# A float32 perceiver with two expert layers: the negated maxima move from a product of their own into free rows of the queries' low product, and the expert loop is staggered across its boundaries

**Trace summary.** One profiled execution on the slowest core, in us unless ns is written; L12 is line 12 of the kernel. 1 busy time (PEld: TensorE's weight loads), 2 busy tenths in 40 slices (PEclk: granted clock), 3 DMA queues, 4 the chain that ended last, 5 costly groups with the idle time before them and its releaser, 6 DMA issues.

```text
span 2166.9 us, 37407 instructions
## 1 busy us (share of the span) xinstructions
PE 1915.0 (88%) x12774; PEld 1418.8 (65%) x12886; DVE 1340.1 (62%) x2518; ACT 782.2 (36%) x1411; POOL 776.1 (36%) x544
## 2 busy tenths in 40 slices
PE   5999999999999999999999999866797699995872
PEld 3677777777777777777777777643534467773762
DVE  5676776776776776776667766658614655557104
ACT  3444444444444454454454454302210132221120
POOL 3435535445444544544454454216001000000461
PEclk9999999999999999999999999888898889997776
DMA  7011110111110110011111110110002000003574
GB/s 279 21 42 30 50 41 30 50 41 30 50 41 30 36 54 30 30 50 34 37 40 40 41 39 2 57 34 1 1 0 97 1 1 1 1 1 107 160 236 155
DMA packets 50617, 109.48 MB, mean 51 GB/s; under 512 B 8546, under 2 KB 24251, under 8 KB 49933
## 3 DMA queue, kind: packets, MB, share of 16 engines
q1 hardware_dynamic: 47500, 100.63, 14.2%
q0 software_dynamic: 3072, 8.26, 1.2%
HBM read 96.42 MB, written 12.58 MB: 50 GB/s over the span
## 4 chain that ended last, share of the span: by engine, by line
PE 71%; DVE 13%; issue 8%; ACT 3%; POOL 2%; DMA 2%; DVEq 0%; ACTq 0%; POOLq 0%; SPq 0%
PE psum L667 9%; PE psum L691 8%; PE psum L571 6%; PE psum L572 6%; PE psum L573 6%; PE psum L532 5%; PE psum L685 4%; PE psum L615 4%; PE psum L662 3%; PE psum L948 3%; DVE arena L1450 2%; PE psum L878 2%; PE psum L1090 2%; DVE keys_parts L1489 2%; POOL arena L2032 2%
## 5 line engine op out<-in xcount | busy, mean ns | idle before, releaser
L2018 POOL TENSOR_TENSOR arena<-arena 128x1024 f32<-128x1024 f32 x144 | 347.8, 2415 | 165.3 <-ACT arena L1197 164.7
L1450 DVE TENSOR_REDUCE arena<-psum 128x1 f32<-128x512 f32 x400 | 270.2, 687 | 152.6 <-PE psum L615 146.7
L667 PE MATMUL psum<-q_hi,keys_parts 128*128 128x256 f32 (+1 forms) x832 | 291.1, 374 | 0.0
L1197 ACT ACTIVATE arena<-psum 128x512 f32<-128x512 f32 (+1 forms) x416 | 240.4, 595 | 127.4 <-PE psum L667 102.2
L1184 ACT ACTIVATE arena<-arena 128x256 f32<-128x256 f32 (+1 forms) x209 | 87.3, 418 | 524.5 <-DVE arena L1507 524.5
L691 PE MATMUL psum<-arena 128*128 128x256 f32 (+1 forms) x832 | 235.2, 405 | 0.0
L667 PE MATMUL psum<-q_lo,keys_parts 128*128 128x256 f32 (+1 forms) x832 | 213.0, 278 | 0.0
L2007 POOL TENSOR_TENSOR arena<-arena 128x256 f32<-128x256 f32 (+1 forms) x176 | 130.0, 739 | 198.9 <-DVE arena L1512 198.6
L615 PE MATMUL psum<-keys_parts,q_max 128*128 128x512 f32 (+1 forms) x528 | 198.2, 406 | 3.0 <-DVE arena L1450 2.6
L1489 DVE TENSOR_TENSOR keys_parts<-arena,keys_parts 64x512 fp32r<-64x512 f32 (+1 forms) x272 | 155.2, 570 | 67.7 <-ACT keys_parts L1147 63.6
L571 PE MATMUL psum<-w_hi,ctx_hi 128*128 128x512 f32 (+1 forms) x418 | 187.2, 448 | 3.0 <-ACT keys_parts L1147 3.0
(11 more groups left out here) (283 smaller groups left out, 3508.2 us busy)
## 6 DMA issues: line engine op xcount, KB each, us to landing
arena<-in_ctxT SPq DMA_DIRECT2D x48, 512.0 KB, 4.4
arena<-in_ctx SPq DMA_DIRECT2D x48, 512.0 KB, 3.6
arena<-in_w_gu SPq DMA_DIRECT2D x16, 768.0 KB, 6.6
expert_rows<-zeros SPq DMA_DIRECT2D x8, 768.0 KB, 9.3
arena<-in_w_dn SPq DMA_DIRECT2D x16, 384.0 KB, 6.0
arena<-expert_rows SPq DMA_DIRECT2D x8, 768.0 KB, 5.5
arena<-in_w_q SPq DMA_DIRECT2D x1, 2048.0 KB, 8.1
arena<-in_w_o SPq DMA_DIRECT2D x1, 2048.0 KB, 14.6
```

What stands on the lines that cost most here:

```text
L667: mm = nc.tensor.matmul(sbank[0:n, c, g * 4 * S:(g + 1) * 4 * S], keys_parts[:, 2 * c + g, t * P:t * P + n], part[:, 2 * c + g].rearrange( ...
L1197: nc.scalar.activation(PT[t % 2][0:n, c], sbank[0:n, c], ACT.Exp).then_inc(s["exp_done"], 1)
L1450: ins = nc.vector.tensor_reduce(maxq[:, u:u + 1, q], bank[:, 0:n], AX, ALU.max)
L2018: nc.gpsimd.tensor_tensor(accP[0:n], accP[0:n], PT[t % 2][0:n], ALU.add).then_inc(s["acc_done"], 1)
```

**Starting point.**

- time, median of three: 2175.77 us
- the profiled execution's own time: 2168.67 us
- its span in the trace: 2166.9 us
- granted TensorE clock, mean: 0.923
- TensorE busy: 1915.0 us (88%)
- TensorE weight loads: 1418.8 us (65%)
- VectorE busy: 1340.1 us (62%)
- ScalarE busy: 782.2 us (36%)
- GpSimd busy: 776.1 us (36%)
- chain that ended last, by engine: PE 71%, DVE 13%, issue 8%, ACT 3%, POOL 2%, DMA 2%

**Computes.**

```python
def xattn(query, key_value, Wq, bq, Wk, bk, Wv, bv, Wo, bo):      # 16 heads of 16
    Q = query @ Wq.T + bq
    K = key_value @ Wk.T + bk
    V = key_value @ Wv.T + bv
    ...
    scores = jnp.einsum('bhsd,bhtd->bhst', Q, K) * scale
    attn = jax.nn.softmax(scores, axis=-1)
    ctx = jnp.einsum('bhst,bhtd->bhsd', attn, V)
    ...
    return ctx @ Wo.T + bo

def moe(x, gate_w, gate_up_proj, down_proj, shared...):            # 64 experts, 6 a token, I = 96
    scores = jax.nn.softmax(xf @ gate_w.T, axis=-1)
    topk_w, topk_idx = jax.lax.top_k(scores, K)
    ...
    gx = xp[buf_tok]                                               # 64 slots for each expert
    gu = jnp.einsum('ech,ehi->eci', gx, gate_up_proj)
    g, u = jnp.split(gu, 2, axis=-1)
    hid = jax.nn.silu(g) * u
    eo = jnp.einsum('eci,eih->ech', hid, down_proj) * buf_w[..., None]
    routed = ... .at[buf_tok].add(eo)
    return routed + shared
```

**Change tried.** The product with ones is dropped. In its place the queries' low product carries the maxima: its moving operand `q_lo` has the queries' low part in partitions 0 to 63 and the negated maxima in 64 to 79 (for the first eight tiles) and 96 to 111 (for the other five), and its stationary operand is a new buffer `keys_max`, which has the keys' high part in partitions 0 to 63, copied there by DMA from `keys_parts` for each chunk of 512 columns, and constants 0 or 1 in 64 to 127. The low-by-low term of the scores is so left out. Buffers that the new one displaces (rows, w_o0, w_r1, w_s1, w_sd1, the source of the zeros that clear the expert rows in DRAM) are loaded or written after the loop, in its place. The expert loop is turned so that each turn starts with the second next group's transpose, and the first and last steps are peeled off; gathers are issued one group earlier. In the routing two products move from VectorE to GpSimd and a reduction becomes three additions. At the end, all eight tiles have a buffer, and three of them are weighted by ScalarE and added by GpSimd.

```diff
-ARENA = 35072
+ARENA = 33024
 SUMS = CT - 1
 PHASE = 8
 SUMP = CT - 2
+MAX_AT = (64, 96)
...
-W1A = KC * H1 * HD1 + KVH1 * KC * 2 * HD1 + H1 * D
+W1A = KC * H1 * HD1 + H1 * D
...
+            keys_max = loop_only.enter_context(nc.sbuf_tensor("keys_max", [P, HQ, TP], F32R))
+        after_loop = sb("after_loop", [P, HQ * TP])
+        at_rows = d["rows"].shape[0]
+        at_r1 = at_rows + KVH1 * KC * 2 * HD1
+        at_s1 = at_r1 + KC * E1
+        at_sd1 = at_s1 + KC * 2 * SI1
+        rows = after_loop[:, 0:at_rows]
+        w_kv1 = after_loop[:, at_rows:at_r1].rearrange("p (h c e) -> p h c e", h=KVH1, c=KC)
+        w_r1 = after_loop[:, at_r1:at_s1].rearrange("p (c e) -> p c e", c=KC)
+        w_s1 = after_loop[:, at_s1:at_sd1].rearrange("p (c e) -> p c e", c=KC)
+        w_sd1 = after_loop[0:I1, at_sd1:at_sd1 + SI1 // I1 * D].rearrange("p (c e) -> p c e", c=SI1 // I1)
+        at_o0 = at_sd1 + SI1 // I1 * D
+        w_o0 = after_loop[:, at_o0:at_o0 + KC * D].rearrange("p (c e) -> p c e", c=KC)
+        no_rows = after_loop[:, at_o0 + KC * D:at_o0 + KC * D + D]
...
-                    if t == PHASE:
-                        pe.wait_ge(s["mdiag_ready"], 1 + 2 * b + 2)
                     if t == 0:
-                        pe.wait_ge(s["mdiag_ready"], 1 + 2 * b + 1)
                         pe.wait_ge(s["q_ready"], 1 + b + 1)
-                        pe.wait_ge(s["ql_ready"], 1 + b + 1)
+                    if t % 4 == 0:
+                        pe.wait_ge(km2_ready[t // 4], 32 * (b + 1))
                     n = tile_rows(t)
+                    used = MAX_AT[1] if t < PHASE else P
                     for c in range(KC):
 
                         pe.wait_ge(s["exp_done"], 1 + 2 * CT * b + (2 * t - 1 + c if t else 0))
-                        nc.tensor.matmul(sbank[0:n, c], ones_bf[:, 0:n],
-                                         mdiag[t // PHASE][:, 4 * c:4 * c + 4, :].rearrange("p a b -> p (a b)"), start=True, stop=False,
-                                         skip_group_check=True)
                         for g in range(2):
-                            for part in (q_hi, q_lo):
-                                mm = nc.tensor.matmul(sbank[0:n, c, g * 4 * S:(g + 1) * 4 * S], keys_parts[:, 2 * c + g, t * P:t * P + n],
-                                                      part[:, 2 * c + g].rearrange("p h q -> p (h q)"), start=False, stop=(part is q_lo),
-                                                      skip_group_check=True)
+                            nc.tensor.matmul(sbank[0:n, c, g * 4 * S:(g + 1) * 4 * S], keys_parts[:, 2 * c + g, t * P:t * P + n],
+                                             q_hi[:, 2 * c + g].rearrange("p h q -> p (h q)"), start=(g == 0), stop=False,
+                                             skip_group_check=True)
+                        if c == 0 and t == 0:
+                            pe.wait_ge(s["ql_ready"], 1 + b + 1)
+                            pe.wait_ge(s["mdiag_ready"], 1 + 2 * b + 1)
+                        if c == 0 and t == PHASE:
+                            pe.wait_ge(s["mdiag_ready"], 1 + 2 * b + 2)
+                        for g in range(2):
+                            mm = nc.tensor.matmul(sbank[0:n, c, g * 4 * S:(g + 1) * 4 * S], keys_max[0:used, 2 * c + g, t * P:t * P + n],
+                                                  q_lo[0:used, 2 * c + g].rearrange("p h q -> p (h q)"), start=False, stop=True,
+                                                  skip_group_check=True)
                         mm.then_inc(s["st_filled"], 1)
...
-            with pe.Fori(0, NG // RING) as it:
-                def slots_to_features(r):
-                    n = RING * it + r
-                    pe.wait_ge(gx_loaded[r], 32 * (it + 1))
-                    pe.wait_ge(gxT_ready, n + 1)
-                    for c in range(KC):
-                        for a in range(EG // 2):
-                            mm = nc.tensor.transpose(psum[:, r % 2, (c * 2 + a) * P:(c * 2 + a + 1) * P], gx[r][:, a, c * P:(c + 1) * P], ident[:])
...
+            slots_to_features(0, 0)
+            slots_to_features(0, 1)
+            gate_up(0, 0)
+            with pe.Fori(0, NG // RING - 1) as it:
+                for i in range(RING):
+                    slots_to_features(it, i + 2)
+                    gate_up(it, i + 1)
+                    down(it, i)
+            for i in range(RING):
+                if i + 2 < RING:
+                    slots_to_features(NG // RING - 1, i + 2)
+                if i + 1 < RING:
+                    gate_up(NG // RING - 1, i + 1)
+                down(NG // RING - 1, i)
...
+            slots_landing(0, 0)
+            slots_landing(0, 1)
+            silu_gate(0, 0)
+            with act.Fori(0, NG // RING - 1) as it:
+                for i in range(RING):
+                    slots_landing(it, i + 2)
+                    silu_gate(it, i + 1)
+                    outputs_landing(it, i)
+            for i in range(RING):
+                if i + 2 < RING:
+                    slots_landing(NG // RING - 1, i + 2)
+                if i + 1 < RING:
+                    silu_gate(NG // RING - 1, i + 1)
+                outputs_landing(NG // RING - 1, i)
+            for i in BY_POOL:
+                act.wait_ge(y_loaded[i], 16)
+                for k in range(K1):
+                    nc.scalar.activation(yb[i][:, k], yb[i][:, k], ACT.Identity, scale=best1[:, i, k:k + 1]).then_inc(y_weighted, 1)
...
-            for part in mdiag:
-                nc.vector.memset(part, 0.0).then_inc(pads_ready, 1)
...
+            for cut, head in ((slice(0, PHASE * P), MAX_AT[0] // HD), (slice(PHASE * P, TP), MAX_AT[1] // HD)):
+                nc.vector.tensor_copy(keys_max[S:P, :, cut],
+                                      blockmask[S:P, head, 0:1].unsqueeze(1).to_broadcast([S, HQ, cut.stop - cut.start])).then_inc(pads_ready, 1)
+            nc.vector.tensor_copy(q_lo[S:P].rearrange("p g h q -> p g (h q)"),
+                                  zeros[S:P].unsqueeze(1).to_broadcast([S, HQ, D])).then_inc(pads_ready, 1)
...
+                lines = q_lo[MAX_AT[phase]:MAX_AT[phase] + 2 * PAIRS].rearrange("p g (e h) q -> p (g e) (h q)", e=2)
+                nc.vector.tensor_tensor(lines, bank[0:2 * PAIRS, 0:P].unsqueeze(1).to_broadcast([2 * PAIRS, PAIRS, P]),
                                         pairmask[:].unsqueeze(2).to_broadcast([2 * PAIRS, PAIRS, P]), ALU.mult).then_inc(s["mdiag_ready"], 1)
...
-                maxima_on_diagonal(b, "diagA", 0, 1 + 2 * CT * b + 2 * PHASE)
+                maxima_on_diagonal(b, "diagA", 0, 1 + 2 * CT * (b + 1))
...
             loop_is_over(dve)
+            dve.wait_ge(loads["rows"], 16)
...
-            with nc.allow_low_precision(reason="sums of a single 1 are exact in bfloat16"):
-                nc.vector.tensor_reduce(chosen, hot1.rearrange("p i k e -> p i e k"), AX, ALU.add).then_inc(chosen_ready, 1)
+            dve.sem_inc(hot_ready, 1)
+            link(nc.vector.tensor_tensor(hot_sums, hot1[:, :, 0:3, :], hot1[:, :, 3:6, :], ALU.add))
+            link(nc.vector.tensor_tensor(chosen, hot_sums[:, :, 0, :], hot_sums[:, :, 1, :], ALU.add))
+            nc.vector.tensor_tensor(chosen, chosen, hot_sums[:, :, 2, :], ALU.add).then_inc(chosen_ready, 1)
...
-            nc.vector.tensor_scalar(routed[:, :, 1, :], routed[:, :, 0, :], rowid[:], None, ALU.mult)
-            last = vsteps.mark(nc.vector.tensor_tensor(routed[:, :, 2, :], routed[:, :, 0, :],
-                                                       pairid[:].rearrange("p i k -> p (i k)").unsqueeze(2).to_broadcast([P, NT * K1, E1]), ALU.mult))
...
-            for i in range(NT):
+            for i in [i for i in range(NT) if i not in BY_POOL]:
                 for k in range(K1):
                     if k == 0:
-                        dve.wait_ge(y_loaded[i % 4], 16 * (i // 4 + 1))
+                        dve.wait_ge(y_loaded[i], 16)
                     if done:
                         dve.wait_ge(combined, done)
-                    nc.vector.scalar_tensor_tensor(x[:, i, :], yb[i % 4][:, k, :], best1[:, i, k:k + 1], x[:, i, :], ALU.mult,
+                    nc.vector.scalar_tensor_tensor(x[:, i, :], yb[i][:, k, :], best1[:, i, k:k + 1], x[:, i, :], ALU.mult,
                                                    ALU.add).then_inc(combined, 1)
                     done += 1
-                dve.wait_ge(combined, done)
-                dve.sem_inc(finished, 1)
...
-                nc.gpsimd.tensor_tensor(q_lo[:], q_full[:], q_hi[:].bitcast(F32), ALU.subtract).then_inc(s["ql_ready"], 1)
+                nc.gpsimd.tensor_tensor(q_lo[0:S], q_full[0:S], q_hi[0:S].bitcast(F32), ALU.subtract).then_inc(s["ql_ready"], 1)
...
+            pool.wait_ge(hot_ready, 1)
+            nc.gpsimd.tensor_tensor(routed[:, :, 1, :], routed[:, :, 0, :], rowid[:].unsqueeze(1).to_broadcast([P, NT * K1, E1]),
+                                    ALU.mult).then_inc(routed_ready, 1)
```

(119 more changed lines are left out.)

108 lines of the change are left out of this document (29 added, 79 removed).

**After the run.** The kernel now needs 4.5% less time.

The changed kernel took 2073.86 us (median of four, 2072.82 to 2085.19) beside 2175.39 us for the kernel before (median of four). The ratio is 0.9554 with a 95% interval of 0.9510 to 0.9598, so it is 4.5% faster, some 97 us. The prediction was 2079 us.

The account below looks back on a forecast made before the run. TensorE was taken to bound the main loop, GpSimd next in the expert loop. Gains of 80 + 15 + 6 + 5 less 9 us gave 97 us, so 2079 us, 8 times in 10 between 2050 and 2106.

Parts of the forecast that it names:

- the costs against them: Constants written ahead of the loop, about 4 us, and loads at the loop's end, about 5 us: 9 us taken off the gain.
- TensorE sets the pace of the main loop: Main loop: in 400 us TensorE is busy for 390, VectorE for 276, ScalarE for 187, GpSimd for 192.
- a dropped product saves its 0.23 us: Main loop: 416 products with ones at about 0.23 us, 97 us in all, of which 80 us were taken as gain.
- allowance of 17 us for a new wait at the boundary: Boundary of two sequences: some saved time turns up as a new wait on VectorE and ScalarE; 80 taken of 97 us.
- the copies of the keys cost nothing: Main loop: copies add about 1.7 MB to a sequence of over 80 us at DMA share 0.12, with several tiles to land in.
- copies that hold back the one queue of SyncE: Main loop: copies waiting between context loads delay each sequence by 8 us, total about 2190 us; chance of slower 0.03.
- the expert loop would give 15 us: Expert loop: TensorE's chain, broken at three turns by store and gather, is mended for a gain of 15 us.
- GpSimd as the next limit: Expert loop: GpSimd, with four indirect DMAs a group, becomes the next limit, so 15 us of at most 27 were taken.
- 27 us of TensorE's idle time: Expert loop: TensorE is busy for 98 of 125 us, so at most 27 us can be had.
- the routing sheds 5 us: Routing: two steps leave VectorE, a gain of 5 us.
- the combination gives 6 us: Combination, 38 us with VectorE busy for 23: three of eight tiles leave VectorE, 6.3 MB must still load; gain 6 us.
- constants ahead of the loop cost 4 us and late loads 5 us: Loop's ends: VectorE writes constants first, about 4 us; rows and w_o0 load before the next layer, about 5 us.

**Why the sum was right, and which of its steps were not.**

The changed kernel took 2073.9 us against 2175.4 us, 4.5% less. Two causes make up nearly all of this. The first is the 416 bfloat16 products with ones that the main loop no longer does: with them put back alone the time rose from 0.955 to 0.985 of the kernel before, 64 us. The second is the order of GpSimd's indirect DMAs in the expert loop: with the expert loop as before the time rose from 0.955 to 0.970, 32 us, and with GpSimd's new order alone and the old loops of TensorE and ScalarE it stayed at 0.955. The forecast was 2079 us. Its two main mechanisms held in kind, but every term of its sum missed, by 10 us too much for the main loop, 15 too little for the expert loop, 4 and 8 too much for the combination and the routing, and 6 too much for the costs against them; that these cancel to within 1 us is luck.

**That TensorE sets the pace of the main loop, and a dropped product saves its 0.23 us.** This was right in kind. Two neighbouring banks of scores now start 0.47 us apart instead of 0.70. The products sum up to 97 us; the forecast took 80 of them, and the loop gained 70 (the 65.5 us of its stretch and 4.4 us of a new wait at its end). Of these 70, putting the product back brought 64; no run shows what the other 6 are. For a sequence, 6.1 us were taken out and its period fell by 4.3, from 82.8 to 78.45 us. The views by stretches say where the other 1.7 us went. This is the one of 14 sequences before (bounds, length, busy TensorE, weight loads, VectorE, ScalarE, GpSimd, clock, DMA share, GB/s):

```profile
154.00:1313.00 1159.00, 1128.18 (x8247) 862.02 (x8344) 811.77 (x1528) 546.98 (x994) 552.54 (x364) 0.96 0.12 39
```

TensorE was idle for 30.8 us of it. After, 14 sequences took 1098 us with TensorE busy for 1051.8, so idle for 46.2. That is 1.1 us more a sequence; the other 0.6 us are work taken out that TensorE's busy time doesn't show as saved (76.4 us less over 14 sequences, where 85 us of products are gone), which I put down to the clock but didn't isolate. The trace bears it out in part: a group of 364 products for the values, the same in all three kernels (`psum<-w_hi,ctx_hi` in the views), took 457 ns each in the mean after the change, 447 before, and 445 with the product put back. The idle time lies where TensorE waits for a chain of ScalarE and VectorE that doesn't get shorter. The timeline of TensorE at one such place, the last keys' context at the end of a sequence, before and then after:

```profile
717.54 1.13 PE L691 MATMUL psum<-arena 128*128 128x256 f32 x4
718.76 0.50 PE L571 MATMUL psum<-ctx_hi,w_hi 128*128 128x512 f32 x1
```

```profile
680.01 1.13 PE L715 MATMUL psum<-arena 128*128 128x256 f32 x4
681.65 0.50 PE L591 MATMUL psum<-ctx_hi,w_hi 128*128 128x512 f32 x1 [0.50 <-DVE ctx_lo L1456]
```

The second line is the first product for the next keys, ahead of which TensorE waits for the context's low part. Before, it started at once, just as VectorE had written that part; after, it is due 0.5 us before VectorE can deliver (VectorE's step there starts after ScalarE's cast and takes 1.53 us), and waits 0.50 us. The groups of TensorE over 14 sequences (busy time, mean of one in ns, idle time before them and what ended it), of the changed kernel and then of the kernel with the product put back, show it as a sum of 7.1 us behind this VectorE step (`ctx_lo`), which the second lacks:

```profile
L591 PE MATMUL psum<-ctx_hi,w_hi 128*128 128x512 f32 (+1 forms) x224 | 90.5, 404 | 25.6 <-DVE arena L1555 12.9 <-DVE ctx_lo L1456 7.1 <-ACT keys_parts L1177 5.7
```

```profile
L591 PE MATMUL psum<-ctx_hi,w_hi 128*128 128x512 f32 (+1 forms) x224 | 90.6, 405 | 19.6 <-DVE arena L1557 12.9 <-ACT keys_parts L1179 5.6
```

At the boundary of two sequences there is also a stretch at half the clock (1.2 GHz of 2.4), in both kernels, behind the longest waits of TensorE there; after, the granted clock is 0.50 while TensorE does 28 products (columns as above):

```profile
690.40:697.00 6.60, 6.07 (x28) 4.59 (x29) 4.83 (x14) 0.52 (x2) 0.00 (x0) 0.50 0.58 181
```

So the forecast's allowance of 17 us for a new wait at the boundary was the right idea and named one of the places, but it was 10 us too small.

**That the copies of the keys cost nothing.** Right: without them in the loop the period was 78.44 us against 78.45, and the kernel took 2072.8 us. The way in which the forecast feared to be slower, copies that hold back the one queue of SyncE, is thereby out. (The copies move 1.6 MB a sequence, not 1.7; and 8 us lost in each of 16 sequences would have been 128 us, 2207 us in all, so the forecast's figure of 2190 us for this case doesn't follow from its own terms.)

**That the expert loop would give 15 us, with GpSimd as the next limit.** The limit was right, the term was mis-sized by half: the stage went from 116.3 to 86.0 us. The forecast named 27 us of TensorE's idle time as the most to be had, and took its busy 98 us for fixed. (That stretch of 125 us began 13 us ahead of the first transpose; within the stage TensorE was busy for 85.8 of 116.3 us.) They weren't fixed: of the 30.3 us gained, 14 are idle time and 16 are busy time. The busy time of the 704 products fell from 85.8 to 69.6 us, since the clock stayed up. Before, GpSimd put the gather for the next turn behind a store; at every turn it stood idle until ScalarE had copied out the first output, and TensorE then waited for the gather's landing. One of GpSimd's four long pauses before, of 7.6 to 9.6 us each:

```profile
2061.06 1.02 POOL L2061 DMA_INDIRECT expert_rows<-arena  x1 [9.37 <-ACT arena L1346]
```

The timeline of TensorE before:

```profile
2036.38 2.13 PE L1102 MATMUL psum<-arena 96*64 96x256 f32 x16
2043.41 1.11 PE L1078 MATMUL psum<-ident,arena 128*128 128x128 f32 x4 [4.90 <-DMA arena<-normed_rows,arena]
2047.65 1.11 PE L1078 MATMUL psum<-ident,arena 128*128 128x128 f32 x4 [3.13 <-DMA arena<-normed_rows,arena]
2048.55 5.27 PE L1090 MATMUL psum<-arena 128*96 128x64 f32 x32
```

After two waits of 4.9 and 3.1 us the 32 products of a group took 5.27 us. After the change the waits are about 1 us for each group, and the same 32 products take 2.85 us. The timelines of TensorE and, for the same group's time, of GpSimd after:

```profile
1994.45 1.08 PE L1126 MATMUL psum<-arena 96*64 96x256 f32 x8
1996.88 0.60 PE L1102 MATMUL psum<-ident,arena 128*128 128x128 f32 x4 [1.35 <-DMA arena<-normed_rows,arena]
1997.32 2.85 PE L1114 MATMUL psum<-arena 128*96 128x64 f32 x32
```

```profile
1990.18 1.03 POOL L2116 DMA_INDIRECT expert_rows<-arena  x1 [0.31 <-issue]
1991.51 0.99 POOL L2116 DMA_INDIRECT expert_rows<-arena  x1 [0.30 <-issue]
1992.81 1.05 POOL L2092 DMA_INDIRECT arena<-normed_rows,arena  x1 [0.30 <-issue]
1994.17 1.01 POOL L2092 DMA_INDIRECT arena<-normed_rows,arena  x1 [0.31 <-DMA expert_rows<-arena]
1995.48 1.03 POOL L2116 DMA_INDIRECT expert_rows<-arena  x1 [0.31 <-issue]
```

GpSimd issues one indirect DMA behind another, 5.3 us for the four of a group (1990.18 to 1995.48). Some 60 of the 64 fall into the stage, 80 us at 1.33 us each, and GpSimd waited 7.2 us more for the last groups' outputs, which is about the 86 us of the stage: this was the sum to make, from the durations that GpSimd already had before (1.0 us and 0.3 us between). Of the two halves of the change to this loop only GpSimd's brings time: with TensorE's turns as before and GpSimd's new order the stage took 84.2 us. With staggered turns and GpSimd's old order, so late gathers, it took 138.1 us, more than before the change, and the kernel 2125.8 us. GpSimd's new order also waits for a store two groups back instead of one; that was not tried by itself.

On the clock, the Trainium skill (TensorE: Matmul & The Clock Gate, section What's actually happening) has activity release it and idleness bring it down. The falls behind TensorE's waits agree with it here: in the run with staggered turns and late gathers 32 products took 5.27 us behind a gap of 7.7 us, and 2.85 us without one. The other half agrees only in part. In that run the clock came back some 9 us after the first gap; after a second gap, of 6.9 us, it stayed at 0.50 with TensorE busy in 87.9 of 90 us by its records, and the measurement decides.

**That the routing sheds 5 us.** Wrong in sign: it took 41.7 us instead of 38.8. The forecast took two steps off VectorE and didn't ask what GpSimd would do to VectorE meanwhile. VectorE's two additions took 6.11 and 5.44 us beside GpSimd's products, and 0.96 and 0.43 us with the products put back on VectorE, where the routing took 36.3 us; the move cost the routing 5.4 us, though the kernel with the products put back was no faster as a whole (2073.8 us). The Trainium skill (SBUF — State Buffer, section Who interferes with whom) says that a VectorE instruction with two inputs in SBUF and a GpSimd instruction that reads SBUF share a read port, and that the later one waits for the other's whole instruction; the trace agrees, with 6.11 us against 0.96.

**That the combination gives 6 us.** It gave 1.9. Three of eight tiles left VectorE, whose 30 steps should have taken 14.6 us at 0.485 each, but they took 21.9. The view by line of VectorE's sum, in the kernel before and in the changed one, has shortest, median and longest duration in ns, then first and last start:

```profile
L1919 DVE SCALAR_TENSOR_TENSOR x<-arena,x x48: 485/485/486, 2138.4 to 2164.3; 128x256 f32<-128x256 f32 x48
```

```profile
L1962 DVE SCALAR_TENSOR_TENSOR x<-arena,x x30: 483/485/1965, 2044.4 to 2068.5; 128x256 f32<-128x256 f32 x30
```

The long ones, up to 1965 ns, lie where GpSimd adds its own tiles. That this is the same interference as in the routing is argued from the trace and wasn't tried by a run.

**That constants ahead of the loop cost 4 us and late loads 5 us.** Neither figure was worked out from a row. The first didn't show: the loop's first scores come at 70.0 us instead of 71.7, though VectorE was busy 40.7 us instead of 33.3 in the first 60; the kernels with the changed main loop start it anywhere from 67.9 to 73.6 us, so 1.7 us are within the scatter. The second did. The chain of waits after has the load of the bias rows between the loop's last step and the next layer:

```profile
1326.14 0.44 DVE arena L1612
1327.50 4.36 DMA after_loop<-in_rows
1331.99 1.43 DVE yT L1622 x2
```

Together: 70 instead of 80 from the loop, 30 instead of 15 from the experts, 2 instead of 6 from the combination, 3 lost instead of 5 won in the routing, and 3 instead of 9 lost at the loop's ends (4.4 us for the rows, 1.7 us won at the start), which with 0.7 us lost between are 96 us by the two traces, where 97 were forecast.

**What to carry to other kernels.**

Work taken off the busiest engine is worth its own duration only where nothing else is just about to be late: list the places where its successor started at once, and see how much slack the other engine's chain had there (here 6.1 us taken out of a sequence were worth 4.3). In a software pipeline, first look at which engine issues the transfer that the next turn waits for, and count that engine's instructions: GpSimd's new order, with its gathers ahead of the stores, was worth 32 us of 2175; rearranging the matmuls around them brought nothing with it and, without it, made the stage 22 us longer than before the change. A wait taken from TensorE may be worth twice its length, as the products behind it then run at the full clock (here 14 us of idle time and 16 us of busy time went together); and work moved from VectorE to GpSimd has to be priced with what it does to the VectorE instructions that run beside it.

**What the runs showed of the hardware that was not expected.**

- TensorE's clock can stay at half for long with hardly any idle time: 90 us at a granted clock of 0.50 with TensorE busy for 87.9 of them, in groups of 32 products with 64 columns, eight with 256 and four transposes. It began behind a wait of 6.9 us. How long the half clock lasts in this mix isn't settled by the wait before it: behind a wait of 7.7 us in the same run it was back after some 9 us, and in the run with the whole expert loop as before it took some 33 us behind two waits of 3.8 and 4.2 us. The same products, with no wait over 1.4 us among them, ran at 0.97. What decides it stays open.
- A bfloat16 addition on VectorE with 512 elements in each of 128 partitions took 5.44 us beside a GpSimd product and 0.43 us without it, 13 times as long.
- 1.6 MB of DMA within SBUF for each sequence of 78 us (a DMA share of 0.23 with it, 0.13 without) left the pace as it was: 78.45 us with and 78.44 without, and each engine's busy time over 14 sequences the same within 0.5 us.
